# A graph network's gathers on GpSimd: one set in 64 fetched row by row by SyncE, pads left out, and the last layer's scores laid by TensorE

## The chip, the cores and the metric

The kernel runs on one core of a Trainium2 chip. The metric is the device time of one execution in microseconds. Five engines work beside each other, each with its own instruction stream, and meet through semaphores: TensorE (PE in the profile), VectorE (DVE), ScalarE (ACT), GpSimd (POOL) and SyncE (SP). A DMA is issued by SyncE, ScalarE or GpSimd and carried out by the core's 16 DMA engines. SPq and ACTq in the profile are those two engines as issuers of DMAs.

## The reference, cut to what matters

12,500 nodes with 128 features, 200,000 edges (`src`, `dst`), sorted by `dst`. Four layers one after the other, each followed by a layer norm over the features:

```python
def _mean_aggregate(x, src, dst, n):                 # layer 0 uses it twice (SAGE1, SAGE2)
    summed = segment_sum(x[src], dst, n)
    cnt = segment_sum(ones, dst, n)
    return summed / maximum(cnt, 1.0)[:, None]
x = layernorm(x + relu(sage(relu(sage(x)))))         # sage: aggr @ W_l + b + x @ W_r
aggr = segment_sum(x[src], dst, n)                   # layer 1 (GIN), then two batch norms
feat = concatenate([x[dst], x[src] - x[dst]])        # layer 2 (EDGE)
out = segment_max(feat @ W.T + b, dst, n)
Wh = h @ W                                           # layer 3 (GAT), row = src, col = dst
e = exp(-leaky_relu(Wh[row] @ a_src + Wh[col] @ a_dst, 0.2))
h_prime = segment_sum(e[:, None] * Wh[col], row, n) / segment_sum(e, row, n)[:, None]
x = layernorm(x + elu(h_prime))
```

So there are five passes over all edges, and each fetches a row of 128 numbers (130 in the last) for every edge.

## The kernel before, in words

**Walks.** A pass over the edges is a walk: SAGE1, SAGE2, GIN, EDGE, GAT (`q` = 0 to 4). The edges are padded to 196 chunks of 1,024, the pads pointing at a node row that is not a result; an edge's place in a chunk is partition `p` and set `j` (8 sets of 128 edges). The last chunk holds 320 edges and 704 pads.

**The ring.** `ring` holds 4 chunks (`RING`), 8 sets each. A lap is four chunks, a walk 49 laps. GpSimd fetches a set with one indirect DMA (`gather_chunk`, L467): 128 rows of the walk's table in HBM, by the 128 indices in `idx_ring`. That is 8 gathers a chunk, 1,568 a walk, 7,840 in the five walks, and 98 more that pick up results after the edge walk (L509). Before it fills a place again it waits until TensorE has finished the steps of the chunk that was there: `steps_to`, read into a register, tells how many, and `steps_done` counts them (L481 to L489). Before a walk it waits until the table of that walk has been stored.

**SyncE** loops over the chunks (`feed_gathers`): `announce` waits until a chunk's gathers have landed and raises `chunks_here` (L342), then `stage_idx` issues the DMA of the indices for the chunk four further on (L336; L332 in the edge walk). In the edge walk it also loads the segment starts (L390) and stores the maxima (L397). Its own program begins with some 30 loads of samples, keys and constants (L328).

**TensorE** does `step(k, buf)` for k = 0 to 294 (`STEPS`): one block of 128 nodes meets one chunk of edges. It reads the chunk's number into a register, waits for the announcement and for the one-hot matrices, and adds up eight matmuls (two passes each) in PSUM (L523). VectorE makes the one-hot of a step (L1100) and adds the PSUM result to `acc` (L1112). A chunk takes one and a half steps on average. In the last third of the SAGE and GIN walks the dense work of finished blocks stands between the steps.

**GAT.** Edges are sorted again by source while SAGE1 runs (`sorted_dram`, packed words with row and column). Before the GAT walk SyncE loads all words at once into `work` (L328, "words_loaded"), VectorE takes the columns and the keys out of them (L1620), and the indices go to `col_dram`. ScalarE loads the 12,544 source scores from `p_dram`, spread over all 128 partitions of `Y` (L965), and in each step copies the 128 scores of the step's block to a PSUM bank (`lay_p`, L980), two steps ahead. VectorE multiplies the one-hot with them (L1156), sums (L1161), adds the gathered rows' part (L1163), ScalarE takes the exponential (L970) and multiplies the one-hot's eight sets by it (`weigh`, L973), and then TensorE does the step.

Of the kernel before, what the change touches and what calls it, by code (L numbers as in the profile page):

```python
# [17 lines left out]
P = 128  # L18
# [3 lines left out]
J = 8  # L22
# [13 lines left out]
Q = J // HALVES  # L36
LAPS = CHUNKS // RING
ROW = D + 2
G = 2
# [11 lines left out]

SAGE1, SAGE2, GIN, EDGE, GAT = range(5)

WALKS_BEFORE = {SAGE1: 0, SAGE2: 1, GIN: 2, GAT: 3}
# [74 lines left out]
def gnn(nc, A, out):  # L129
# [4 lines left out]
    with ExitStack() as ctx:  # L134
        def sb(name, shape, dt=fp32):
            return ctx.enter_context(nc.sbuf_tensor(name, shape, dt))
# [44 lines left out]
        samp = sb("samp", [P, 2], i32)  # L181
        sampf = sb("sampf", [P, 2])
        srow = sb("srow", [1, CHUNKS], i32)
        chunk_at = sb("chunk_at", [1, 2, STEPS], i32)
# [77 lines left out]
        def as_chunks(v):  # L262
# [3 lines left out]
            samples_loaded keys_loaded edges_loaded marks_loaded consts_loaded iotas ready_consts sort_out sort_in  # L266
            sort_flipped sort_turned sorted_out counted_mm tables_mm tabled src_tables_mm src_tabled chunks_here onehot_ready steps_done acc_done
            dve_chain act_chain pool_turn degrees_ready starts_ready starts_out w_own w_mean hot_free squared z_stats_out own_mixed own_out x2_out inv_ready var_ready root_ready first_words first_idx_ready words_loaded words_ready sorted_samples
# [12 lines left out]

        idx_src = {q: by_chunk(A["src"]) for q in (SAGE1, SAGE2, GIN)}
        idx_src[GAT] = by_chunk(col_dram)
        table = {SAGE1: A["x"], SAGE2: h1_rows, GIN: x1_rows, EDGE: z_rows, GAT: wh_rows}

        def settle(engine):
# [39 lines left out]
        def _(sp):  # L326
# [11 lines left out]

            def announce(q, r, lap):

                sp.wait_ge(gathered[r], 16 * J * (q * LAPS + lap + 1))
                sp.sem_inc(S["chunks_here"], 1)  # L342

            def feed_gathers(q):
# [11 lines left out]
            first_idx(SAGE1)  # L356
            dst = A["dst_before"][1:EDGES + 1]
            firsts = dst.rearrange("(c e) -> c e", e=CHUNK)
# [17 lines left out]
            load(eps1[:, :], A["eps"].partition_broadcast(P), "consts_loaded")  # L376
            feed_gathers(SAGE1)
# [4 lines left out]
            feed_gathers(SAGE2)  # L382

            first_idx(GIN)
            feed_gathers(GIN)

# [72 lines left out]
        @block.gpsimd  # L459
        def _(pool):  # L460
            pool.iota(iota_i[:, :], [[1, STEPS]], base=0, channel_multiplier=0).then_inc(S["iotas"], 1)
            pool.iota(part_i[:, :], [[1, 1]], base=0, channel_multiplier=1).then_inc(S["iotas"], 1)

            def gather_chunk(q, r):
                cols = ROW if q == GAT else D
                for j in range(J):
                    pool.indirect_dma_start(  # L467
                        ring[:, r * J + j, 0:cols], None, table[q],
                        bass.IndirectOffsetOnAxis(idx_ring[:, r, j:j + 1], 0)).then_inc(gathered[r], 16)

            def gathers(q):
                for r in range(RING):
                    if q != GAT:
                        pool.wait_ge(idx_here[r], 16 * (q * LAPS + 1))
                    gather_chunk(q, r)
                if q != EDGE:
                    pool.wait_ge(S["src_tabled" if q == GAT else "tabled"], 2)
                with pool.Fori(1, LAPS) as lap:
                    for r in range(RING):
                        pool.wait_ge(idx_here[r], 16 * (q * LAPS + lap + int(q != GAT)))  # L480
                        if q == EDGE:  # L481

                            pool.wait_ge(row_stored[r], 16 * HALVES * lap)
                        else:

                            side = int(q == GAT)
                            n = pool.value_load(steps_to[0:1, side, ds((lap - 1) * RING + r, 1)],  # L487
                                                min_val=1, max_val=STEPS)
                            pool.wait_ge(S["steps_done"], n + WALKS_BEFORE[q] * STEPS)  # L489
                        pool.sem_inc(S["pool_turn"], 1)  # L490
                        gather_chunk(q, r)
# [29 lines left out]
        def _(pe):  # L521
# [12 lines left out]
            def walk(q, between=None):  # L534
# [3 lines left out]
                def step(k, buf):  # L538
                    c = pe.value_load(chunk_at[0:1, side, ds(k, 1)], min_val=0, max_val=CHUNKS - 1)
                    pe.wait_ge(S["chunks_here"], c + (q * CHUNKS + 1))  # L540

                    if q == GAT:
                        pe.wait_ge(S["weights_ready"], k + 1)
                    else:
                        pe.wait_ge(S["onehot_ready"], k + (base + 1))
                    for j in range(J):
                        last = mm(ps[:, buf, 0:D + 1], onehot[:, buf, j, :],
                                  ring[:, ds((c & (RING - 1)) * J + j, 1), 0:D + 1]
                                  .rearrange("p o f -> p (o f)"),
                                  start=j == 0, stop=j == J - 1)  # L550
                    last.then_inc(S["steps_done"], 1)

                step(0, 0)
# [174 lines left out]
            path_sum(S["src_tables_mm"])  # L728
            pe.wait_ge(S["src_tabled"], 2)
            walk(GAT)  # L730

# [4 lines left out]
        def _(act):  # L736
# [238 lines left out]

            def lay_p(k, n):

                c = act.value_load(chunk_at[0:1, 1, ds(k, 1)], min_val=0, max_val=CHUNKS - 1)
                b = (k - c).with_bounds(min_val=0, max_val=ACC_BLOCKS - 1)
                nc.scalar.copy(ps[:, P_BANK + n % 3, 0:P], Y[:, ds(b * P, P)]).then_inc(S["p_laid"], 1)  # L980

            act.wait_ge(S["src_tabled"], 2)
            act.wait_ge(S["p_loaded"], 16)
            act.wait_ge(S["y_padded"], 1)
            for k in range(2):
                lay_p(k, k)
            weigh(0, 0)
            lay_p(2, 2)
# [49 lines left out]
            for k in range(6 * GAT_LOOP + 1, STEPS):  # L1038
                weigh(k, k)
                if k < STEPS - 2:  # L1040
                    lay_p(k + 2, k + 2)
                last_third(k)
# [12 lines left out]
        def _(dve):  # L1055
# [540 lines left out]
            with dve.Fori(0, LOTS // 2 - 1) as i:  # L1596
# [21 lines left out]
                          ).then_inc(S["p_row"], 1)  # L1618
            dve.wait_ge(S["words_loaded"], 16)
            v.tensor_scalar(words_dst, words, (1 << DST_SHIFT) - 1, None, ALU.bitwise_and).then_inc(S["words_ready"], 1)  # L1620
# [55 lines left out]
```

## Time and profile before

| | |
|---|---|
| median of 3 runs | 10324.57 us (10321.64 to 10325.45) |
| the profiled execution | 10321.93 us, its span 10320.1 us |
| granted TensorE clock, mean | 0.665 of 2.4 GHz |
| GpSimd | 7511.5 us busy (73%) |
| TensorE | 4965.7 us busy (48%) |
| VectorE | 4069.3 us busy (39%) |
| ScalarE | 1741.1 us busy (17%) |
| HBM traffic | 71 GB/s over the span |

Busy is the time in which an engine's own unit works; register, branch, semaphore and DMA-issuing instructions do not count. A gather is one GpSimd instruction (DMA_INDIRECT) that writes the descriptors; the rows land later. A wait is idle time of an engine, with what ended it; "issue" is idle time in which it waited for nothing that the profile shows.

### The profile page before, as it was taken

What the parts mean: (1) busy time and instruction counts of PE and PEld (TensorE: products, weight loads), DVE (VectorE), ACT (ScalarE), POOL (GpSimd) and SP (SyncE); (2) the same over time, 40 slices, a digit from 0 to 9 for tenths busy, and PEclk for the clock granted to TensorE, in tenths of its full rate; (3) what the DMA queues carried; (4) which work ended last, traced back from release to release, by engine and by line L of the source; (5) the groups of instructions that cost most, each with busy time, mean ns of one, the idle gap of its engine ahead of it and who ended that gap; (6) DMA issues with size and microseconds to landing.
All of it is one profiled execution on the core that took longest, in us unless ns stands there. A gap on an engine that the chain in (4) does not pass through costs nothing. (4 is left out here: it accounts for less than half of the span.)

```text
span 10320.1 us, 117642 instructions
## 1 busy us (share of the span) xinstructions
PE 4965.7 (48%) x25243; PEld 4601.9 (45%) x25244; DVE 4069.3 (39%) x6469; ACT 1741.1 (17%) x4842; POOL 7511.5 (73%) x7945
## 2 busy tenths in 40 slices
PE   4455466544444665444445553333333144444555
PEld 4444455544444554444444443333333134444444
DVE  4555522322222443222223332222222566666777
ACT  0111111100000110000000121111111034444566
POOL 7777777777777777777777627777777557777776
PEclk7666677766666776666667755566656576666666
DMA  4222222222222222222222225555555242222222
GB/s 95 54 53 54 56 63 63 58 53 53 53 53 54 64 64 54 53 53 53 53 53 54 51 66 131 132 133 132 132 131 132 69 86 54 54 54 54 54 65 63
DMA packets 814680, 736.42 MB, mean 71 GB/s; under 512 B 384100, under 2 KB 661531, under 8 KB 814011
## 3 DMA queue, kind: packets, MB, share of 16 engines
q0 software_dynamic: 254016, 522.34, 20.9%
q1 hardware_dynamic: 480480, 161.83, 6.9%
q10 hardware_dynamic: 79936, 49.08, 1.6%
q8 instruction: 140, 2.29, 0.1%
q14 instruction: 108, 0.88, 0.0%
HBM read 595.62 MB, written 137.01 MB: 71 GB/s over the span
## 5 line engine op out<-in xcount | busy, mean ns | idle before, releaser
L523 PE MATMUL ps<-ring,onehot 128*128 x18880 | 3683.4, 377 | 3826.1 <-SPq L342 2729.9
L523 PEld LDWEIGHTS ps<-ring,onehot 128*128 128x128 f32 x18880 | 3469.0, 285 | 4023.8 <-issue 4023.6
L467 POOL DMA_INDIRECT ring<-z_rows,idx_ring x1568 | 1479.4, 944 | 660.5 <-issue 476.9
L467 POOL DMA_INDIRECT ring<-wh_rows,idx_ring x1568 | 1481.0, 945 | 595.5 <-issue 474.5
L467 POOL DMA_INDIRECT ring<-x_rows,idx_ring x1568 | 1479.4, 943 | 495.5 <-issue 477.3
L467 POOL DMA_INDIRECT ring<-h_rows,idx_ring x1568 | 1479.5, 944 | 493.4 <-issue 477.6
L467 POOL DMA_INDIRECT ring<-in_x,idx_ring x1568 | 1486.0, 948 | 479.1 <-issue 476.0
L1100 DVE SCALAR_TENSOR_TENSOR onehot<-key,first_node,ps 128x1024 f32<-128x1024 f32 x1180 | 1508.4, 1279 | 685.2 <-issue 658.5
L1112 DVE TENSOR_TENSOR acc<-acc,ps 128x129 f32 x1178 | 336.7, 286 | 3212.5 <-PE ps L523 3210.3
L1559 DVE TENSOR_TENSOR_SCAN work<-onehot,work,ps 128x1024 f32<-128x1024 bf16 x195 | 457.7, 2347 | 1454.5 <-PE ps L526 1454.5
L526 PE MATMUL ps<-ident,ring 128*128 128x128 f32 x1568 | 385.8, 427 | 1208.6 <-SPq L342 1208.6
L526 PEld LDWEIGHTS ps<-ident,ring 128*128 128x128 f32 x1568 | 307.5, 223 | 1268.8 <-SPq L342 1252.8
L973 ACT ACTIVATE onehot<-onehot,work 128x128 f32<-128x128 f32 x2360 | 721.3, 388 | 9.7
L526 PE MATMUL ps<-ident,work 128*128 128x128 f32 x1862 | 447.8, 396 | 163.5 <-DVE work L1265 162.7
L927 ACT COPY ring<-ps 128x1024 f32<-128x1024 f32 x196 | 198.7, 1014 | 1737.5 <-PE ps L526 1737.5
L526 PEld LDWEIGHTS ps<-ident,work 128*128 128x128 f32 x1862 | 381.6, 219 | 164.3 <-DVE work L1265 163.3
L1156 DVE TENSOR_TENSOR work<-onehot,ps 128x1024 f32<-128x1024 f32 x295 | 360.3, 1221 | 69.4 <-DVE onehot L1100 68.8
L1161 DVE TENSOR_REDUCE work<-work 128x8 f32<-128x1024 f32 x295 | 357.2, 1211 | 0.1
L862 ACT COPY Y<-ps 128x128 f32<-128x128 f32 x98 | 26.0, 265 | 1903.3 <-PE ps L526 1903.3
L769 ACT ACTIVATE work<-acc,inv 128x128 f32<-128x128 f32 x196 | 78.7, 402 | 1444.2 <-DVE acc L1112 1347.4
L830 ACT COPY ps<-Y 128x1024 f32<-128x1024 f32 x157 | 162.4, 1035 | 807.4 <-DVE Y L1373 481.7
L773 ACT COPY work<-ps 128x256 f32<-128x256 f32 x196 | 72.9, 372 | 969.7 <-PE ps L526 964.2
(180 smaller groups left out, 3208.9 us busy)
## 6 DMA issues: line engine op xcount, KB each, us to landing
max_rows<-ring SPq DMA_DIRECT2D x392, 256.0 KB, 4.0
onehot<-starts_dram SPq DMA_DIRECT2D x196, 256.0 KB, 3.7
ring<-in_x,idx_ring POOLq DMA_INDIRECT x1568
ring<-h_rows,idx_ring POOLq DMA_INDIRECT x1568
ring<-x_rows,idx_ring POOLq DMA_INDIRECT x1568
ring<-z_rows,idx_ring POOLq DMA_INDIRECT x1568
ring<-wh_rows,idx_ring POOLq DMA_INDIRECT x1568
idx_ring<-in_src SPq DMA_DIRECT2D x784, 4.0 KB
```

Of the source, the lines that this page charges most:

```text
L467: pool.indirect_dma_start(ring[:, r * J + j, 0:cols], None, table[q], bass.IndirectOffsetOnAxis(idx_ring[:, r, j:j + 1], 0)).then_inc(gath ...
L523: return nc.tensor.matmul(o, lhsT, rhs, start=start, stop=stop)
L526: return nc.tensor.transpose(o, a, ident[:, :])
L769: nc.scalar.mul(fed_b[:, b % 2, 0, :], acc[:, b, 0:D], inv[:, b:b + 1]).then_inc(fed[n], 1)
L830: nc.scalar.copy(halves(sort_ps, stage)[:, :, 1, :], halves(tile, stage)[:, :, 1, :]).then_inc(S["sort_in"], 1)
L927: nc.scalar.copy(ring[:, r * J:(r + 1) * J, 0:D], ps[:, BACK_BANK:BACK_BANK + 2, :].rearrange("p a (j f) -> p (a j) f", f=D)).then_inc(S[" ...
L973: last = nc.scalar.mul(at, at, score[:, n % 3, j:j + 1])
L1100: return c, v.scalar_tensor_tensor(out=onehot[:, buf, :, :], in0=wide(key[:, ds(c * J, J)], P), scalar=first_node[:, ds(block_of(k, c), 1) ...
L1112: v.tensor_tensor(to, to, ps[:, buf, 0:D + 1], ALU.add).then_inc(S["acc_done"], 1)
L1156: up(v.tensor_tensor(products, onehot[:, buf, :, :], ps[:, P_BANK + buf, 0:P].unsqueeze(1).to_broadcast([P, J, P]), ALU.mult))
L1161: link(v.tensor_reduce(score[:, buf, :], products, mybir.AxisListType.X, ALU.add))
L1559: v.tensor_tensor_scan(out=maxT[:, a, :], data0=starts_b[:, a, :], data1=rowsT[:, a, :], initial=-BIG if first else maxT[:, 1 - a, J * P - ...
```

## The change

1. `feed_helped` takes the place of `feed_gathers` in SAGE1, SAGE2 and GIN. Two laps (8 chunks, 64 sets) are a pair, 24 pairs and a last lap make the walk. Of the last set of the pair's last chunk the 128 rows are fetched by SyncE, with one DMA for each row, into one of two new places behind the ring; the row numbers come from a new input `help_src` through `help_idx` into registers, up to 20 at a time, and the rows are issued in seven batches behind seven announcements of the pair. GpSimd gathers 7 sets in that chunk. TensorE works out the place of set 7 from the chunk's number.
2. The edges of the last chunk are laid set by set (inputs `src_placed`, `dst_placed`), so that the pads fill whole sets; 3 sets are gathered there in place of 8, in EDGE 4. The GAT words of the last chunk have a load of their own.
3. In GAT `lay_p` moves from ScalarE to TensorE: a matmul of one row of ones with 128 scores, three steps ahead, after the scores of the step and before the wait for its weights. `Y` gets the scores in one partition only.

```diff
+HELPED = (SAGE1, SAGE2, GIN)
+PAIR = 2 * RING
+PAIRS = LAPS // 2
+HELP_SLOT = RING * J
+HELP_BATCHES = (20, 20, 20, 20, 20, 16, 12)
...
-        ring = sb("ring", [P, RING * J, ROW])
+        ring = sb("ring", [P, HELP_SLOT + 2, ROW])
...
+            def stage_help(m):
+                sp.dma_start(help_idx[0:1, :], A["help_src"][ds(m, 1), :]).then_inc(S["help_here"], 16)
+
+            def help_rows(q, m, slot, first, n):
+
+                _, nodes = nc.values_load_multi_w_load_instructions(
+                    help_idx[0:1, first:first + n], engines=[mybir.EngineType.SP])
+                for i, node in enumerate(nodes):
+                    p = first + i
+                    sp.dma_start(ring[p:p + 1, HELP_SLOT + slot, 0:D],
+                                 table[q][ds(node.with_bounds(min_val=0, max_val=NODES - 1), 1), :]
+                                 ).then_inc(S["helped"], 16)
+
+            def feed_helped(q):
+
+                before = HELPED.index(q) * PAIRS
+
+                def pair(m, slot, more=True):
+                    sp.wait_ge(S["help_here"], 16 * m + 16 * (before + 1))
+                    settle(sp)
+                    done = 0
+                    for i in range(PAIR):
+                        lap, r = 2 * m + i // RING, i % RING
+                        if i == PAIR - 1:
+                            sp.wait_ge(S["helped"], 16 * P * m + 16 * P * (before + 1))
+                            settle(sp)
+                        announce(q, r, lap, pair=(m, i // RING))
+                        stage_idx(q, r, (lap + 1) * RING + r)
+                        if i < len(HELP_BATCHES):
+                            help_rows(q, m, slot, done, HELP_BATCHES[i])
+                            done += HELP_BATCHES[i]
+                        if i == len(HELP_BATCHES) - 1 and more:
+                            stage_help(m + 1)
...
-            load(as_chunks(words), by_place, "words_loaded")
+            load(as_chunks(words)[:, 0:CHUNKS - 1, :], by_place[:, 0:CHUNKS - 1, :], "words_loaded")
+            with nc.allow_non_contiguous_dma(reason="last chunk set by set"):
+                load(as_chunks(words)[:, CHUNKS - 1, :],
+                     sorted_dram[EDGES - CHUNK:EDGES, :].rearrange("(j p) o -> p (j o)", p=P), "words_loaded")
...
-            def gather_chunk(q, r):
+            def gather_chunk(q, r, sets=J):
                 cols = ROW if q == GAT else D
-                for j in range(J):
+                for j in range(sets):
...
+                if q in HELPED:
+                    with pool.Fori(0, PAIRS - 1) as m:
+                        for i in range(PAIR):
+                            refill(i % RING, 2 * m + (1 + i // RING), J - 1 if i == RING - 1 else J)
...
+                for r in range(RING - 1):
+                    refill(r, LAPS - 1)
+                refill(RING - 1, LAPS - 1, last_sets(q))
...
+                    at = (c & (RING - 1)) * J
                     for j in range(J):
+                        place = at + j
+                        if j == J - 1 and q in HELPED:
+
+                            far = ((c & (PAIR - 1)) + 1) >> 3
+                            place = (at + (J - 1) + far + (far & (c >> 3))).with_bounds(min_val=0, max_val=HELP_SLOT + 1)
...
+                def lay_p(k, buf, ready=None):
+
+                    c = pe.value_load(chunk_at[0:1, 1, ds(k, 1)], min_val=0, max_val=CHUNKS - 1)
+                    b = (k - c).with_bounds(min_val=0, max_val=ACC_BLOCKS - 1)
+                    if ready is not None:
+                        pe.wait_ge(S["scores_ready"], ready)
+                    mm(ps[:, P_BANK + buf, 0:P], ones[0:1, :], Y[0:1, ds(b * P, P)]).then_inc(S["p_laid"], 1)
...
+                    with pe.Fori(0, (STEPS - 4) // 3) as i:
+                        for n in (1, 2, 3):
+                            lay_p(3 * i + (n + 3), n % 3, ready=3 * i + (n + 1))
+                            step(3 * i + n, n % 3)
...
-            act.dma_start(Y[:, 0:NODES], p_dram.partition_broadcast(P)).then_inc(S["p_loaded"], 16)
+            act.dma_start(Y[0:1, 0:NODES], p_dram.rearrange("(o n) -> o n", o=1)).then_inc(S["p_loaded"], 16)
...
-                    lay_p(6 * i + (n + 2), n + 2)
```

## Rows read from the trace of the kernel before

**Rows 1.** The page: the span, and the busy time of the engines.
```profile
span 10320.1 us, 117642 instructions
PE 4965.7 (48%) x25243; PEld 4601.9 (45%) x25244; DVE 4069.3 (39%) x6469; ACT 1741.1 (17%) x4842; POOL 7511.5 (73%) x7945
```
**Rows 2.** By windows, L467 alone: SAGE2 and EDGE; busy, clock, DMA share, GB/s.
```profile
1982.00:3939.00 1957.00, 1479.17 (x1568) 0.68 0.23 56
...
6097.00:8054.00 1957.00, 1478.87 (x1568) 0.60 0.51 131
```
**Rows 3.** GpSimd's waits: us in total, times, longest.
```profile
POOL ring L467 <- PE ps L523: 28.3, 16, 22.0
```
**Rows 4.** Timeline of SyncE, static loads: start us, us.
```profile
22.88 0.43 SPq L328 DMA_DIRECT2D w_r<-in_W_r  x1
...
28.10 0.29 SPq L328 DMA_DIRECT2D sage_bias<-in_biases  x1
...
8338.53 0.29 SPq L328 DMA_DIRECT2D samp<-sorted_dram  x1
```
**Rows 5.** Timeline of SyncE, DMAs with addresses in registers, each seen alone.
```profile
6608.70 0.56 SPq L397 DMA_DIRECT2D max_rows<-ring  x1
...
6609.46 0.55 SPq L397 DMA_DIRECT2D max_rows<-ring  x1
...
1007.38 0.33 SPq L336 DMA_DIRECT2D idx_ring<-in_src  x1
```
**Rows 6.** Timeline at the end of SAGE2; idle time before and its releaser in brackets.
```profile
3938.28 1.28 DVE L1100 SCALAR_TENSOR_TENSOR onehot<-key,first_node,ps 128x1024 f32<-128x1024 f32 x1 [0.78 <-issue]
...
3942.06 3.67 PE L523 MATMUL ps<-ring,onehot 128*128 x16 [2.56 <-SPq L342]
```
**Rows 7.** Timeline inside SAGE1: two steps of TensorE in a row.
```profile
1017.38 5.20 PE L523 MATMUL ps<-ring,onehot 128*128 x32 [6.15 <-SPq L342]
```
**Rows 8.** Timeline at the end of SAGE1.
```profile
1969.34 3.58 PE L523 MATMUL ps<-ring,onehot 128*128 x16 [2.70 <-SPq L342]
...
1974.04 1.95 PE L523 MATMUL ps<-ring,onehot 128*128 x16
...
1982.23 0.95 POOL L467 DMA_INDIRECT ring<-h_rows,idx_ring  x1 [15.82 <-DMA h_rows<-Y]
```
**Rows 9.** The chain that ended last, where it leaves GpSimd.
```profile
10280.29 2.56 DMA ring<-wh_rows,idx_ring
```
**Rows 10.** Timeline at the ends of GIN and EDGE.
```profile
5916.79 2.05 PE L523 MATMUL ps<-ring,onehot 128*128 x16 [3.33 <-SPq L342]
...
8058.48 1.97 PE L526 MATMUL ps<-ident,ring 128*128 128x128 f32 x8 [8.90 <-SPq L342]
```
**Rows 11.** The start of GAT: timeline, and the page's row of the spread.
```profile
8303.59 0.38 SPq L328 DMA_DIRECT2D work<-sorted_dram  x1
8304.01 34.81 SPq L328 DMA_DIRECT2D samp<-sorted_dram  x2
...
8308.84 0.35 ACTq L965 DMA_DIRECT2D Y<-p_dram  x1
...
8340.34 0.98 DVE L1620 TENSOR_SCALAR onehot<-work 128x1568 int32<-128x1568 int32 x1 [35.49 <-DMA work<-sorted_dram]
...
8372.41 0.94 POOL L467 DMA_INDIRECT ring<-wh_rows,idx_ring  x1 [22.02 <-PE ps L523]
...
Y<-p_dram ACTq DMA_DIRECT2D x1, 6272.0 KB, 20.3
```
**Rows 12.** Timeline of SyncE at the kernel's start.
```profile
4.57 13.19 SPq L328 DMA_DIRECT2D Y<-in_dst_before  x4
17.81 5.03 SPq L328 DMA_DIRECT2D w_l<-in_W_l  x1
```
**Rows 13.** Timeline: ScalarE's weights in GAT, a one-row matmul in SAGE1.
```profile
8369.82 2.44 ACT L973 ACTIVATE onehot<-onehot,work 128x128 f32<-128x128 f32 x8
...
1965.51 0.48 PE L523 MATMUL ps<-sage_bias,ones 1*128 1x128 f32 x2
```

More of the change, by code:

```diff
@@ L52 @@
 SAGE1, SAGE2, GIN, EDGE, GAT = range(5)
+HELPED = (SAGE1, SAGE2, GIN)
[3 more added lines that the diff above has]
+HELP_BATCHES = (20, 20, 20, 20, 20, 16, 12)
+assert sum(HELP_BATCHES) == P and len(HELP_BATCHES) < PAIR and LAPS == 2 * PAIRS + 1 and RING == 4 and J == 8
 WALKS_BEFORE = {SAGE1: 0, SAGE2: 1, GIN: 2, GAT: 3}
@@ L182, in gnn @@
         sampf = sb("sampf", [P, 2])
+        help_idx = sb("help_idx", [1, P], i32)
         srow = sb("srow", [1, CHUNKS], i32)
@@ L280, in gnn, with last_sets, sets_of_walk, sets_to @@
             for w in ("fed", "turned", "copied", "mixed", "used", "stored"))
-        idx_src = {q: by_chunk(A["src"]) for q in (SAGE1, SAGE2, GIN)}
+        idx_src = {q: by_chunk(A["src_placed"]) for q in (SAGE1, SAGE2, GIN)}
         idx_src[GAT] = by_chunk(col_dram)
         table = {SAGE1: A["x"], SAGE2: h1_rows, GIN: x1_rows, EDGE: z_rows, GAT: wh_rows}
+        def last_sets(q):
+            return LAST_HALVES * Q if q == EDGE else LAST_SETS
+        def sets_of_walk(q, r):
+            if r < RING - 1:
+                return J * LAPS
+            return J * LAPS - (J - last_sets(q)) - (PAIRS if q in HELPED else 0)
+        def sets_to(q, r, lap):
+            before = sum(sets_of_walk(w, r) for w in range(q))
+            if isinstance(lap, int) and lap == LAPS - 1:
+                return before + sets_of_walk(q, r)
+            return before + J * (lap + 1)
         def settle(engine):
@@ L337, in stage_idx, with announce @@
                              ).then_inc(idx_here[r], 16)
-            def announce(q, r, lap):
-                sp.wait_ge(gathered[r], 16 * J * (q * LAPS + lap + 1))
-                sp.sem_inc(S["chunks_here"], 1)
+            def announce(q, r, lap, pair=None):
+                if pair is not None and r == RING - 1:
+                    m, k = pair
+                    to = (2 * J - 1) * m + (sets_to(q, r, k) - k)
+                else:
+                    to = sets_to(q, r, lap)
+                sp.wait_ge(gathered[r], 16 * to)
+                sp.sem_inc(S["chunks_here"], 1)
@@ new lines, in feed_helped @@
+            def feed_helped(q):
[16 more added lines that the diff above has]
+                            stage_help(m + 1)
+                stage_help(0)
+                with sp.Fori(0, PAIRS // 2 - 1) as i:
+                    for slot in range(2):
+                        pair(2 * i + slot, slot)
+                pair(PAIRS - 2, 0)
+                pair(PAIRS - 1, 1, more=False)
+                for r in range(RING):
+                    announce(q, r, LAPS - 1)
@@ L477, in gathers, with refill @@
                     pool.wait_ge(S["src_tabled" if q == GAT else "tabled"], 2)
-                with pool.Fori(1, LAPS) as lap:
-                    for r in range(RING):
[L480 to L491, printed above, removed]
+                def refill(r, lap, sets=J):
+                    pool.wait_ge(idx_here[r], 16 * (q * LAPS + lap + int(q != GAT)))
+                    if q == EDGE:
+                        pool.wait_ge(row_stored[r], 16 * HALVES * lap)
+                    else:
+                        side = int(q == GAT)
+                        n = pool.value_load(steps_to[0:1, side, ds((lap - 1) * RING + r, 1)],
+                                            min_val=1, max_val=STEPS)
+                        pool.wait_ge(S["steps_done"], n + WALKS_BEFORE[q] * STEPS)
+                    pool.sem_inc(S["pool_turn"], 1)
+                    gather_chunk(q, r, sets)
+                if q in HELPED:
+                    with pool.Fori(0, PAIRS - 1) as m:
+                        for i in range(PAIR):
+                            refill(i % RING, 2 * m + (1 + i // RING), J - 1 if i == RING - 1 else J)
+                    for r in range(RING):
+                        refill(r, LAPS - 2, J - 1 if r == RING - 1 else J)
+                else:
+                    with pool.Fori(1, LAPS - 1) as lap:
+                        for r in range(RING):
+                            refill(r, lap)
+                for r in range(RING - 1):
+                    refill(r, LAPS - 1)
+                refill(RING - 1, LAPS - 1, last_sets(q))
             gathers(SAGE1)
```

46 lines of the change are left out of this document (26 added, 20 removed).

## The prediction

> **What bounds the kernel now.** I read the page first. GpSimd is busy 7511.5 us of 10320.1, far ahead of TensorE and VectorE [rows 1]. The view by windows then says that it is the bound throughout: between the first and the last gather of a walk, 1,568 gathers stand in 1957.00 us, 1.248 us each (0.94 of work, 0.30 to the next), with the DMA engines at 0.23 of their time and equally at 0.51 in the edge walk [rows 2]. So a gather costs GpSimd 1.248 us whatever the traffic. The waits confirm it: in the five walks GpSimd waits for TensorE 28.3 us in all, 22.0 of them once [rows 3]. Outside the walks it stands idle where the next walk's table is not yet written. Two kinds of time can be won: gathers taken out inside a walk (1.248 us each), and a chain shortened where GpSimd waits.
>
> **The help.** A pair of laps is 8 chunks, 64 gathers; SyncE takes one of them over, 24 times in each of three walks: 72 gathers, 72 x 1.248 = 89.9 us, if SyncE keeps up. A pair then takes GpSimd 63 x 1.248 = 78.6 us, and in that time SyncE must issue 128 one-row DMAs. No row shows such a DMA with its address in a register, so I bound it. The issue: a one-descriptor load took 0.29 us and a 67-descriptor one 0.29 [rows 4]; with 128 descriptors it took 0.43 back to back [rows 4] and 0.33 alone with its address in a register [rows 5]. I take 0.29, because the number of descriptors is that of the first row. The register work between: two stores with addresses in registers started at 6608.70 and 6609.46, the first took 0.56, so 0.20 passed between [rows 5]. The row numbers: the code asks for up to 20 in one call. VectorE's idle time before a one-hot, which contains one such register load with arithmetic and more, is 0.78 [rows 6]; once per batch this is at most 0.04 a row, once per row 0.78. I take 0.04, since the call is per batch. A row then costs 0.29 + 0.20 + 0.04 = 0.53, lower bound 0.49, upper bounds 0.67 (issue 0.43) and 1.27 (a load each). Per pair: 128 x 0.53 = 67.8; eight announcements, each with its index load, at 0.20 + 0.33 + 0.05 = 0.58 [rows 5], 4.6; the list of the next pair 0.5; the wait for the last row to land about 2.6, as a gather lands 2.56 after its issue ends [rows 9]. Sum 75.5 us against 78.6: it fits with 3 us to spare, and 128 rows break it from 0.55 a row.
>
> What is late meanwhile. Behind a batch of 20 rows stands the next announcement. 20 x 0.53 + 0.58 = 11.2 us of work for a chunk of 9.98 makes SyncE 1.2 us later each chunk, some 6 after five; the batches of 16 and 12 give it back. Behind an announcement stands TensorE, and behind it GpSimd's gather three chunks on: 3 x 9.98 - 2.56 = 27.4 us after a chunk has landed GpSimd wants its place back, and TensorE needs 5.2 for two steps, up to 8 or 9 where a step waits for VectorE [rows 7]. Some 18 us are to spare: 6 late cost nothing. Only the start of the first walk is tight: SyncE comes to it only after its constant loads, of which that at 28.10 is one of the last [rows 4], with two chunks landed already, and works them off at 11.2; I put 1 us there, bounds 0 and 5. TensorE's place arithmetic for set 7 hides under the wait in a step, except in the few steps at the end of a walk: 1.5 us over three walks, bounds 0 and 3.
>
> The Trainium skill ("DMA: Bandwidth & Descriptors", section "Why a DMA increments its semaphore by 16 and not by 1") gives 512 sequencer cycles for one DMA instruction on earlier generations, which at its 1.2 GHz for SyncE is an estimated 0.43 us; it speaks against this change. The 128-descriptor rows at 0.43 agree with it, the 0.29 and 0.33 rows do not, and the measurement decides; with 0.43 the sum comes out as in the first rival.
>
> **The pads.** In the last chunk 5 of 8 gathers go in four walks and 4 in the edge walk: 24 x 1.248 = 30.0 us at most. They count only as far as the end of each walk waits for the last chunk.
> - Walk 1: TensorE's step at 1969.34 waits 2.70 us for the announcement [rows 8], the chain from there to the stores and the next gather at 1982.23 has no slack. With the chunk 6.2 earlier the step starts as soon as the one before it and its interleaved work are done, 2.7 earlier; as TensorE has not stood idle, it also runs nearer to the 1.95 us of the next step than to 3.58 [rows 8]. Together 4.2, of 6.2 possible.
> - Walk 2: wait 2.56, step 3.67 against 1.95 [rows 6, 8], one-hot ready at 3939.56, so 2.5 + 1.1 = 3.6.
> - Walk 3: wait 3.33 [rows 10]; 3.0.
> - Edge walk: wait 8.90 [rows 10] against 5.0 saved: 4.7.
> - Last walk: the chain of what ended last leaves GpSimd at 10280.29, which is the landing of the chunk before the last [rows 9], and after that VectorE's steps set the pace while the last chunk lands beside them. 0.
>
> Sum 15.5, bounds 5 and 25.
>
> **The start of the last walk.** ScalarE no longer spreads the scores of 12,544 nodes to 128 partitions; one row is loaded and TensorE lays it with a one-row matmul. Now the sorted words are asked for at 8303.59 and used at 8340.34, 35.5 us later, and SyncE's next load is stuck 34.81 us behind them [rows 11]. The same shape, in four loads at the kernel's start, was issued in 13.19 us and let the next load through 5.03 later, 18.3 us in all [rows 12]. What is different is the 6272 KB of the spread, issued at 8308.84, in the middle [rows 11]. Without it I expect the words some 17 us earlier (the separate load of the last chunk, 1024 words of 4 bytes, gives about 1 back): 16. GpSimd waits 22.02 us for the first step of this walk [rows 11], so all 16 count, and 22 is the most. Lower bound 0, if something else holds the queue.
>
> Inside the last walk TensorE gets a register load and a one-row matmul more per step. Such a matmul took 0.48 for two passes and a register load 0.78 with all around it [rows 6, 13]: 1.26 us per step. It stands before the wait for the weights, which come at least 2.44 us after the scores it waits for (ScalarE's eight multiplications) [rows 13], so it is hidden. Without the cover: 295 x 1.26 = 372 us on TensorE, but 1957 us over 295 steps is 6.6 a step against 3.8 + 1.3 = 5.1. Nothing. ScalarE is relieved of one copy a step and is not on the path.
>
> **The sum.** -89.9 - 15.5 - 16 + 1 + 1.5 = -118.9. The profiled execution took 10321.93 us: 10203.0. The median of the runs lies 2.6 above it: 10205.7.
>
> **The rivals.**
> 1. SyncE's issue costs 0.43 a row. Then a row is 0.67, a pair 128 x 0.67 + 7.7 = 93.5 us against 78.6, SyncE is the bound from the second pair on and TensorE and GpSimd follow it. Each walk loses 24 x 14.9 = 358 less the 18 us of room, three walks 1020 against the -118.9: 11,226 us. It ends slower. It decides above 0.55 a row; at 0.575 (81.3 a pair, 3 x (24 x 2.7 - 18) = 140) it has eaten the gain. For it: the 0.43 rows with their 128 descriptors; against it: 0.29 and 0.33.
> 2. One register load for every row, up to 0.78: a row 1.27, a pair 170; 3 x (24 x 91.6 - 18) - 119 = some 6400 more, 16,700 us at the upper bound; at half that load a row is 0.88, a pair 120, and it ends near 13,100. The trace has no load of several numbers, so nothing excludes it but the one call in the code.
> 3. SyncE is just over its budget, a row at 0.56 or 0.57: 0.7 to 2.0 us too much a pair, the room of 18 us absorbs most of it, 0 to 90 us lost: 10,206 to 10,296.
> 4. The rows of SyncE, all in the queue beside the gathers, slow something else (the gathers themselves, or the landing they wait for). The edge walk at twice the DMA share with the same 1.248 speaks against it. With 0.02 us more per gather in three walks, 94 us: about 10,300.
> 5. The change does not do what it says: the rows land too late and GpSimd waits at each pair. 2 us a pair would be 144: 10,350.
>
> **Chances.** Forecast 0.70; rival 1 0.11; rival 2 0.05; rival 3 0.08; rival 4 0.03; rival 5 0.03. The forecast's own range: all at their best -89.9 - 25 - 22 = -137, so 10,187; all at their worst -89.9 - 5 - 0 + 5 + 3 = -87, so 10,238. With rival 3 and part of 4 it holds 8 in 10: 10,183 to 10,300. Rivals 1 and 2 and half of 5 are slower (0.18), 0.02 lies within 0.2% (about 21 us, what a measurement of this kernel can tell from no change), 0.80 is faster.
>
> **What would show it.** Right: 7,938 - 96 = 7,842 gathers at the same 1.248; SyncE's row DMAs 0.5 us apart, 128 in under 79 us; few waits of GpSimd for TensorE inside the first three walks; GpSimd's wait before the last walk's fifth chunk about 6 us in place of 22.02; the sorted words used some 19 us after they are asked for. Wrong: rows 0.6 us or more apart, SyncE without idle time, GpSimd's waits for TensorE growing from pair to pair; or the sorted words as late as now.

## The result

The changed kernel takes 10,199.91 us (10,196.44 to 10,200.31) against 10,324.46 us of the kernel before, measured beside it (10,321.64 to 10,325.45), four runs each: a ratio of 0.988, 95% interval 0.9866 to 0.9894. It is faster by 124.6 us; the prediction was 10,205.7, 118.9 us faster.

The page of the changed kernel, the two rows that answer to [rows 1]:

```profile
span 10197.9 us, 150658 instructions
PE 5133.4 (50%) x25833; PEld 4712.4 (46%) x25834; DVE 4069.1 (40%) x6469; ACT 1689.2 (17%) x4546; POOL 7419.4 (73%) x7849
```

GpSimd has 96 instructions fewer and is 92 us less busy. Of the 33,000 instructions that came in, 28,500 are SyncE's: the row DMAs and the register work around them.

By windows, the gathers (L546) of the second walk and of the edge walk, as in [rows 2] (us, busy time and count, granted clock, DMA share, GB/s):

```profile
1949.00:3871.00 1922.00, 1452.33 (x1539) 0.69 0.23 58
5997.00:7950.00 1953.00, 1475.61 (x1564) 0.60 0.51 131
```

1,922 us over 1,539 gathers is 1.249 us each, against 1.248 before, in a walk with 3,072 row DMAs beside them. SyncE's rows don't slow the gathers by more than 0.001 us.

What GpSimd waited for (us in total, times, longest), where [rows 3] had 28.3, 16 and 22.0:

```profile
POOL ring L546 <- PE ps L616: 24.6, 55, 6.5
POOL ring L546 <- DMA x_rows<-X: 20.6, 1, 20.6
POOL ring L546 <- DMA h_rows<-Y: 20.0, 1, 20.0
```

The longest wait for TensorE is 6.5 where it was 22.0; the forecast was about 6. The gaps before the second and third walk are longer than before (20.0 against 15.82 of [rows 8], 20.6 against 18.0). A gap is counted from a walk's last gather. With the pads left out that gather ends five gathers (6.2 us) earlier, and what the next table does not come earlier by is added to the gap.

SyncE's timeline inside SAGE1, two batches of rows, each behind the index load of an announcement:

```profile
1004.04 0.36 SPq L364 DMA_DIRECT2D idx_ring<-in_src_placed  x1
1006.00 8.42 SPq L386 DMA_DIRECT2D ring<-in_x  x20
1014.69 0.36 SPq L364 DMA_DIRECT2D idx_ring<-in_src_placed  x1
1016.42 6.44 SPq L386 DMA_DIRECT2D ring<-in_x  x16
```

The register load and the row DMA of SAGE2 by line (duration in ns: least, median and most; then the first and last start in us):

```profile
L382 SPq TENSOR_LOAD <-help_idx x504: 937/1387/1637, 32.4 to 5772.7; - x168
...
L386 SPq DMA_DIRECT2D ring<-h_rows x3072: 224/228/294, 1963.3 to 3836.8; - x192
```

A row DMA takes 0.228 us. Twenty of them stand in 8.42 us, so they start (8.42 - 0.23) / 19 = 0.43 us apart; the median over all is 0.412. Ahead of a batch of 20 stands one load of 20 registers, 1.387 us, 0.07 a row. With the 0.412, a row costs 0.48 us.

Timeline at the ends of the walks, as [rows 6, 8 and 10]. In SAGE1: the two steps of the last full chunk and the first of the last chunk; in SAGE2 and GIN: the two steps of the last full chunk; in the edge walk the last wait; and the next gather behind SAGE1 and behind the edge walk.

```profile
1927.48 3.80 PE L616 MATMUL ps<-ring,onehot 128*128 x16 [3.76 <-SPq L375]
...
1933.37 3.65 PE L616 MATMUL ps<-ring,onehot 128*128 x16
...
1938.15 1.95 PE L616 MATMUL ps<-ring,onehot 128*128 x16
...
1949.43 0.94 POOL L546 DMA_INDIRECT ring<-h_rows,idx_ring  x1 [20.01 <-DMA h_rows<-Y]
...
3868.89 3.67 PE L616 MATMUL ps<-ring,onehot 128*128 x16 [5.18 <-SPq L375]
...
3873.68 1.95 PE L616 MATMUL ps<-ring,onehot 128*128 x16
...
5810.90 3.75 PE L616 MATMUL ps<-ring,onehot 128*128 x16 [5.93 <-SPq L375]
...
5814.94 1.95 PE L616 MATMUL ps<-ring,onehot 128*128 x16
...
7952.82 1.97 PE L619 MATMUL ps<-ident,ring 128*128 128x128 f32 x8 [2.57 <-SPq L375]
...
7964.59 0.94 POOL L602 DMA_INDIRECT ring<-max_rows,pick_idx  x1 [14.72 <-issue]
```

In the first three walks no step waits for the last chunk any more; the wait has moved one chunk up, to the last full one, which leaving out pads does not bring earlier.

Timeline at the start of GAT, as [rows 11]:

```profile
8197.71 18.32 SPq L356 DMA_DIRECT2D work<-sorted_dram  x2
...
8202.89 0.25 ACTq L1086 DMA_DIRECT2D Y<-p_dram  x1
...
8218.33 0.98 DVE L1726 TENSOR_SCALAR onehot<-work 128x1568 int32<-128x1568 int32 x1 [19.57 <-DMA work<-sorted_dram]
...
8250.41 0.94 POOL L546 DMA_INDIRECT ring<-wh_rows,idx_ring  x1 [6.51 <-PE ps L616]
```

The words are used 20.6 us after they are asked for, where it was 36.7 (forecast: 19).

**Where the 122.2 us between the two spans lie.** The 87 gathers missing in SAGE1, SAGE2 and GIN (72 helped, 15 of pads) shorten them by 37.0, 35.7 and 35.6 = 108.3. The three gaps behind them give back 4.2, 2.7 and 2.4 = 9.3. The edge walk with its end is 6.4 shorter, the wait at the start of GAT 15.5. That is 120.9; the remaining 1.3 lies in small differences of the other stretches. The last walk gives nothing: it issues 5 gathers less, and the time from its last gather to the end grew from 28.9 to 35.1.

### The profile page after: what moved, and what is told of

The parts are those of the page before. It is cut to its first block and busy times, and to the rows that moved or that the text cites. A ratio compares the mean times of both kernels' runs of the same rounds, so it can differ in the third digit from the quotient of the medians.

```text
span 10197.9 us, 150658 instructions
## 1 busy us (share of the span) xinstructions
PE 5133.4 (50%) x25833; PEld 4712.4 (46%) x25834; DVE 4069.1 (40%) x6469; ACT 1689.2 (17%) x4546; POOL 7419.4 (73%) x7849
## 5 line engine op out<-in xcount | busy, mean ns | idle before, releaser
L546 POOL DMA_INDIRECT ring<-z_rows,idx_ring x1564 | 1475.6, 943 | 661.5 <-issue 476.5
L546 POOL DMA_INDIRECT ring<-wh_rows,idx_ring x1563 | 1475.7, 944 | 578.0 <-issue 473.6
L546 POOL DMA_INDIRECT ring<-x_rows,idx_ring x1539 | 1452.1, 944 | 489.8 <-issue 464.3
L546 POOL DMA_INDIRECT ring<-h_rows,idx_ring x1539 | 1452.3, 944 | 489.1 <-issue 463.6
L546 POOL DMA_INDIRECT ring<-in_x,idx_ring x1539 | 1457.5, 947 | 470.5 <-issue 464.0
L616 PE MATMUL ps<-Y,ones 1*128 x590 | 191.8, 416 | 349.1 <-DVE work L1271 340.0
L616 PEld LDWEIGHTS ps<-Y,ones 1*128 1x128 f32 x590 | 120.6, 253 | 414.4 <-issue 411.2
```

The costliest lines, as they stand in the source:

```text
L546: pool.indirect_dma_start(ring[:, r * J + j, 0:cols], None, table[q], bass.IndirectOffsetOnAxis(idx_ring[:, r, j:j + 1], 0)).then_inc(gath ...
L616: return nc.tensor.matmul(o, lhsT, rhs, start=start, stop=stop)
```

## The experiments

"Before" is the kernel before, run on the same chip as the kernel it is compared with; its median was between 10,323.7 and 10,330.5 us, so differences are given against the run beside each.

**The parts alone.** The first three are the changed kernel with two of its three parts taken out, but all three keep the last chunk's edges where the changed kernel has them, set by set. First the help alone: the pads are fetched, and ScalarE lays the scores as before.

```diff
-LAST_SETS = -(-IN_LAST // P)
-LAST_HALVES = -(-IN_LAST // (CHUNK // HALVES))
+LAST_SETS = J
+LAST_HALVES = HALVES
...
-                def lay_p(k, buf, ready=None):
...
-            act.dma_start(Y[0:1, 0:NODES], p_dram.rearrange("(o n) -> o n", o=1)).then_inc(S["p_loaded"], 16)
+            act.dma_start(Y[:, 0:NODES], p_dram.partition_broadcast(P)).then_inc(S["p_loaded"], 16)
```

> SyncE's rows alone; the pads are fetched again and ScalarE lays the scores as before. My account: the 72 gathers taken off GpSimd are worth 72 x 1.248 = 89.9 us and nothing of it is lost, since SyncE's pair stays below 78.6 us: 10,235 us against 10,324.5 of before. Rival: part of the help is only visible because the other two parts make room for it (late announcements at the walks' ends, the start of the last walk); then the gain alone is 70 us or less, 10,255 or more.

Measured: 10,246.18 us (10,243.35 to 10,246.40), ratio 0.9925 (0.9909 to 0.9942). That is 77.5 less than before, 12 short of 89.9, between the account and its rival.

The pads alone: no help, and ScalarE lays (the hunks of the laying are those above, left out here).

```diff
-HELPED = (SAGE1, SAGE2, GIN)
+HELPED = ()
...
-            feed_helped(SAGE1)
+            feed_gathers(SAGE1)
```

> Only the pads of the last chunk are left out (24 gathers fewer); GpSimd fetches all other sets, ScalarE lays the scores. My account: only what the end of each walk waits for counts, about 2 + 4 + 4 + 6 + 0 = 16 us: 10,308.5 us. Rival: every gather left out counts with 1.248 us, 30 us: 10,294.5. Second rival: the ends wait for other work, 0 to 5 us: 10,320 or more.

Measured: 10,306.64 us (10,304.43 to 10,308.64), ratio 0.9984 (0.9974 to 0.9993), 17.0 less than before. As expected.

The laying alone: no help, and the pads are fetched.

```diff
-HELPED = (SAGE1, SAGE2, GIN)
+HELPED = ()
...
-LAST_SETS = -(-IN_LAST // P)
+LAST_SETS = J
```

> TensorE lays the last layer's scores and Y gets them in one partition; pads are fetched and GpSimd does all gathers. My account: the words of the last walk are no longer held up by the spread load, GpSimd's wait of 22.0 us before its fifth chunk there falls to about 6.5: minus 16 us, 10,308.5. Rival: TensorE's extra register load and matmul in each step slow the last walk: 10,315 or more although the wait falls. The loads of the last chunk's words set by set stay in, about plus 1 us.

Measured: 10,317.60 us (10,314.35 to 10,319.72), ratio 0.9994 (0.9984 to 1.0004). Only 6.1 less than before, which the interval does not tell from no change, and 10 short of 16, although its timeline shows the wait at the start of GAT gone down as in the changed kernel (22.02 before):

```profile
3946.06 3.81 PE L616 MATMUL ps<-ring,onehot 128*128 x16 [5.05 <-SPq L375]
...
8364.01 0.94 POOL L546 DMA_INDIRECT ring<-wh_rows,idx_ring  x1 [5.82 <-PE ps L616]
```

So two of the three parts alone brought some 10 us less than their terms, and the sum of the three, 100.6, is 24 short of the whole. The missing time is in the gaps ahead of the walks, whose sums are given below. The first row above shows one of them: TensorE's step for the last chunk of SAGE2 waits 5.05, not 2.56 as in [rows 6].

**What the laid-out last chunk does.** Both kernels have the last chunk laid set by set and yet fetch its pads. All pads point at one row, so the last five sets fetch the same row 128 times each. In the kernel before, the pads lay spread over the eight sets, 88 in each. Three kernels take this apart: the help and the laying again, with the edges where the kernel before has them, and the laying with pads that fetch different rows.

```diff
     def placed(a):
-        return np.concatenate([a[:-CHUNK], a[-CHUNK:].reshape(J, P).T.reshape(-1)])
+        return a
...
-        "src_placed": placed(np.concatenate([src, pad])),
+        "src_placed": placed(np.concatenate([src, np.arange(len(pad), dtype=src.dtype)])),
```

(The first hunk is that of the two kernels without the new places, the second that of the third.)

> SyncE fetches its set of 64 row by row in the first three walks, and nothing else: the last chunk's edges stay where the kernel before has them, all pads are fetched, and the last layer's words are loaded as before. If the 12 us that the help alone fell short of its 72 x 1.248 = 89.9 us came from the laid-out last chunk, whose last sets each fetch one pad row 128 times: 10,324.5 - 89.9 = 10,235, and the idle time ahead of the second and third walk stays near 16 and 18 us. If the help itself costs at the ends of the walks: 10,246 again, with those gaps near 18 and 21 us.

Measured: 10,237.86 us (10,237.54 to 10,240.52) against 10,330.49 before, ratio 0.9911 (0.9895 to 0.9928): 92.6 less.

> TensorE lays the last layer's scores and the spread load of the words is gone, and nothing else: the last chunk's edges stay where the kernel before has them. If the 10 us that the laying alone fell short of its 16 us came from the laid-out last chunk with its pads fetched: 10,324.5 - 16 = 10,308, and the gaps ahead of the walks are those of the kernel before. If the laying itself gives some of it back: 10,317 again.

Measured: 10,312.60 us (10,309.55 to 10,315.19) against 10,330.49, ratio 0.9983 (0.9973 to 0.9993): 17.9 less.

> The laying alone with the laid-out last chunk, all pads fetched, but the pads of a set fetch different rows in place of one row 128 times. It changes what the pads add to a row that is no result. If many reads of one row are what is slow: the packets of the last gathers are back near 0.25 us, the last gather lands some 1.7 us after it is issued, the gaps ahead of the walks are 9 to 10 us shorter in sum, and the time is 10,308. If the row they fetch doesn't matter and the order of the edges does: 10,317 as before.

Measured: 10,310.24 us (10,308.95 to 10,313.14) against 10,330.49, ratio 0.9982 (0.9972 to 0.9992): 20.3 less. TensorE's step for SAGE2's last chunk, in the same view as above, waits 2.04 us in place of 5.05:

```profile
3941.02 3.69 PE L616 MATMUL ps<-ring,onehot 128*128 x16 [2.04 <-SPq L375]
```

The DMA view shows why. It is taken over the same stretch, 3935 to 3942 us, in which SAGE2's last gathers are issued and land; packets, MB and the time that they took, as a share of 16 engines. First the kernel before:

```profile
q0 software_dynamic: 160, 0.33, 26.1%
```

The laying alone, one pad row fetched:

```profile
q0 software_dynamic: 140, 0.31, 63.6%
```

The same with different rows:

```profile
q0 software_dynamic: 158, 0.32, 16.5%
```

A packet of the gathers' queue took 7 x 16 x 0.636 / 140 = 0.51 us with one row, 0.12 us with different ones, and 0.18 in the kernel before. In the middle of the same walk of the kernel before (2500 to 3500 us), where there are no pads, it is 0.13; so it is the one row that is slow, and not the different rows, which here follow each other, that are fast. The last gather lands later for it: the index load behind its announcement comes 5.2 us after the last gather's end (3940.68 to 3945.88) against 1.6 with different rows (3939.28 to 3940.84), and 2.6 in the kernel before (3939.32 to 3941.88).

The traces' gaps before the second, third and edge walk in sum: 216.2 us before; 226.2 and 226.0 with the help and the laying alone; 217.7 and 219.4 without the new places; 213.1 with different rows. The expected 9 to 10 us shorter came out as 13 (226.0 to 213.1).

**Inside the changed kernel.** The last pair does the same with all parts of the change in, both on one chip. The first hunk is in both, the second only in the one with different rows:

```diff
-LAST_SETS = -(-IN_LAST // P)
+LAST_SETS = J
...
-        "src_placed": placed(np.concatenate([src, pad])),
+        "src_placed": placed(np.concatenate([src, np.arange(len(pad), dtype=src.dtype)])),
```

> The changed kernel with all pads fetched again: the last chunk stays laid set by set, GpSimd fetches all of its 8 sets, and the pads all fetch one row. If what leaving the pads out brings is the walk ends' 16 us and, besides, the slow reads of one row 128 times (10 to 14 us, as the laying alone with one pad row and with different rows showed): 10,199.9 + 16 + 12 = 10,228. If it is the number of gathers alone: 10,216.

> The same, with the pads fetching different rows, which changes what they add to a row that is no result. If the one row is what is slow: 10,216, some 12 us below the same kernel with one pad row, and TensorE's wait for the last chunk near 2 us in place of 5. If the row does not matter: no difference between the two.

Measured, one pad row: 10,236.88 us (10,235.85 to 10,238.94), ratio 0.9911 (0.9894 to 0.9927); different rows: 10,220.39 us (10,218.47 to 10,221.60), ratio 0.9894 (0.9877 to 0.9910); before 10,329.0 beside both. They are 16.5 us apart, with no overlap, where 12 were expected. GpSimd's waits ahead of the walks, first with one row:

```profile
POOL ring L546 <- DMA z_rows<-onehot: 186.9, 1, 186.9
...
POOL ring L546 <- DMA x_rows<-X: 22.2, 1, 22.2
POOL ring L546 <- DMA h_rows<-Y: 20.6, 1, 20.6
```

and with different rows:

```profile
POOL ring L546 <- DMA z_rows<-onehot: 182.4, 1, 182.4
...
POOL ring L546 <- DMA x_rows<-X: 16.7, 1, 16.7
POOL ring L546 <- DMA h_rows<-Y: 14.8, 1, 14.8
```

15.8 of the 16.5 us stand in these three gaps. Not all of it is the landing. At the end of SAGE1 the index load behind the announcement comes 4.7 us after the last gather's end with one row and 1.6 with different rows, 3.1 of the 5.8 us there. Most of the rest is TensorE's: its first two steps of the last chunk took 3.81 and 3.53 us with one row, 3.22 and 1.95 with different ones, at a mean granted clock of 0.71 against 0.91 in the two gaps.

Against the kernel before, the one with different rows is 108.6 us faster and the changed kernel 124.6: leaving the pads out is worth 16.0 more there. With one row it would be 92.1, and leaving them out worth 32.5.

**The start of GAT.** The changed kernel with one line back: the scores are again spread over 128 partitions, though TensorE reads one.

```diff
-            act.dma_start(Y[0:1, 0:NODES], p_dram.rearrange("(o n) -> o n", o=1)).then_inc(S["p_loaded"], 16)
+            act.dma_start(Y[:, 0:NODES], p_dram.partition_broadcast(P)).then_inc(S["p_loaded"], 16)
```

> The changed kernel, but the scores are again loaded to all 128 partitions (6272 KB in place of 49 KB); TensorE still lays them from partition 0. My account: the gain at the start of the last walk came from that load alone, so the sorted words are again used some 35 us after they are asked for, GpSimd waits about 22 us before the fifth chunk, and the time is 10,200 + 16 = 10,216. Rival: the gain came from ScalarE being freed, or from TensorE laying earlier: 10,200 to 10,202, with the wait still near 6.5 us.

Measured: 10,215.67 us (10,212.97 to 10,217.41), ratio 0.9897 (0.9880 to 0.9914), 15.8 more than the changed kernel. Its timeline has SyncE stuck again, and GpSimd's wait is back at 23.0:

```profile
8193.99 34.33 SPq L356 DMA_DIRECT2D work<-sorted_dram  x1
```

The whole gain there is the spread's. That TensorE lays the scores costs nothing: with the spread in both, the last walk takes 1,976.8 us from its first gather to its last here, and the same 1,976.8 with the pads alone, where ScalarE lays.

Up to the last walk this kernel is the changed kernel, so its trace also shows how far two executions of one code differ at the end of SAGE1. The step that took 3.65 us above (1933.37) and the gap behind it are here:

```profile
1931.71 1.95 PE L616 MATMUL ps<-ring,onehot 128*128 x16
...
1946.05 0.94 POOL L546 DMA_INDIRECT ring<-h_rows,idx_ring  x1 [16.96 <-DMA h_rows<-Y]
```

By windows, with the granted clock behind TensorE's busy time, 1933 to 1937 of the changed kernel and 1930 to 1934 of this one:

```profile
1933.00:1937.00 4.00, 4.00 (x21) 0.51 0.12 23
...
1930.00:1934.00 4.00, 4.00 (x32) 1.00 0.17 30
```

In both, TensorE had waited 3.8 to 3.9 us for the chunk and begun at a clock of 0.50, the lower of its two levels (1.2 GHz). In this execution the clock was at the upper level (2.4 GHz) for the second step; in the changed kernel's it was not, and the gap is 3.1 us longer. So a difference of 3 us in this gap between two traces says nothing of the kernels.

**How near SyncE is to its limit.** For one row in four, a quarter of it is fetched a second time, into a spare place: 160 row DMAs a pair.

```diff
+                    if p % 4 == 0:
+                        sp.dma_start(pair_ring[p:p + 1, :, :].rearrange("p a j -> p (a j)").bitcast(fp32),
+                                     table[q][ds(node.with_bounds(min_val=0, max_val=NODES - 1), 1), 0:RING * J]
+                                     ).then_inc(S["helped"], 16)
```

> The changed kernel, and SyncE issues 32 more row DMAs in each pair, a quarter of a row each to a tile that nothing reads then (the result is unchanged). In the changed kernel rows are 0.41 us apart and SyncE works about 69.5 us of the 78.6 of a pair. My account: 69.5 + 32 x 0.41 = 82.7 us a pair, SyncE is the bound from then on, 4.1 us a pair over; about 18 us of room are used up once in each walk: 3 x (24 x 4.1 - 18) = 241, so 10,441 us, with GpSimd's waits for TensorE growing in all three walks. Without the room: 10,495. Rival: issuing engines overlap and the pair's rows are not the bound: 10,200 to 10,230.

Measured: 10,403.48 us (10,399.68 to 10,406.56), ratio 1.0079 (1.0062 to 1.0095). The side is the expected one; the time is 38 us below the expected 10,441, half a microsecond a pair. Pairs follow each other at 82.0 us, so SyncE's work for a pair of the changed kernel is 82.0 - 32 x 0.41 = 69 us, against 63 x 1.248 = 78.6 of GpSimd. GpSimd's waits for TensorE:

```profile
POOL ring L550 <- PE ps L620: 262.3, 185, 5.8
```

In the trace the three walks are 79.1, 61.9 and 61.1 us longer than in the changed kernel, from first gather to last. Without any room it would be 24 x 3.3 = 79: the second and third walk absorb 17 to 18 us, the first none.

**One register load a row.** The same 128 rows a pair, with each row's number loaded by itself.

```diff
-                _, nodes = nc.values_load_multi_w_load_instructions(
-                    help_idx[0:1, first:first + n], engines=[mybir.EngineType.SP])
-                for i, node in enumerate(nodes):
+                for i in range(n):
                     p = first + i
+                    _, (node,) = nc.values_load_multi_w_load_instructions(
+                        help_idx[0:1, p:p + 1], engines=[mybir.EngineType.SP])
```

> The changed kernel with one register load for each row in place of one for 20 rows. A load of 20 took 1.39 us (0.07 a row). If a load of one number costs about 0.33 us with its gap, a row is 0.41 + 0.33 = 0.74 and a pair 128 x 0.74 + 8 = 103 us against 78.6: 3 x (24 x 24 - 18) = 1680 us more, about 11,880. This is the prediction's second rival at its real price. Rival: a load costs by the number it brings (0.07 each), then nothing changes, 10,200.

Measured: 14,065.85 us (two runs, 14,061.54 and 14,070.15), ratio 1.3626 (1.3599 to 1.3653). Far slower than expected; the register load's row shows why:

```profile
L384 SPq TENSOR_LOAD <-help_idx x9216: 425/494/1421, 31.2 to 9664.8; - x197
```

0.494 us for one number, a row every 0.96, a pair every 132.7. Three walks at 24 x (132.7 - 78.6) = 1,298 more are 3,895 over the changed kernel's 10,200, 14,095 us, less the room.

**A version that beats both.** ScalarE fetches one set more, set 6, in the first 16 pairs of SAGE2 and GIN, with the same code as SyncE; two more places behind the ring take it. To make room in SBUF the kernel also lays `edge_bias` and the two index lists into parts of other tiles.

```diff
+HELPED_TOO = (SAGE2, GIN)
+TOO_PAIRS = 16
...
+            def help_too(q):
...
+                        for i, node in enumerate(nodes):
+                            p = done + i
+                            act.dma_start(ring[p:p + 1, HELP_SLOT + 2 + slot, 0:D],
+                                          table[q][ds(node.with_bounds(min_val=0, max_val=NODES - 1), 1), :]
+                                          ).then_inc(S["too_helped"], 16)
```

> The changed kernel, and ScalarE, idle in the first two thirds of SAGE2 and GIN, fetches one more set of each of the first 16 pairs of these two walks row by row, in two more places: 32 gathers fewer. My account: minus 32 x 1.248 = 39.9 us, 10,160 us, and SyncE's rows stay 0.41 us apart. Rival: the rows of SyncE and ScalarE meet (same DMA engine, same path of issue), SyncE's rows come 0.5 us or more apart and SyncE becomes the bound: 10,200 or more.

Measured: 10,163.09 us (10,160.67 to 10,165.84), ratio 0.9844 (0.9828 to 0.9861): 36.8 us below the changed kernel, of 32 x 1.248 = 39.9. ScalarE's row DMA costs what SyncE's does:

```profile
L1017 ACTq DMA_DIRECT2D ring<-h_rows x2048: 228/229/542, 1962.6 to 3184.1; - x187
```

## Why the prediction was right, and where it was not

- **The bound.** Right. The help without the new places takes 92.6 us off where 72 x 1.248 = 89.9 were put down, and gathers keep their price beside the rows (1.249).
- **A row of SyncE.** The mechanism was right, but the sizes were off in both directions, and that they partly cancelled in the sum was luck. The issue was put at 0.29, from a static load, and took 0.228; the register numbers were put at 0.04 a row, taken from a load of one register, and cost 0.07, since a load of 20 takes 1.387 and not 0.78. 0.48 in all against 0.53, just under the lower bound of 0.49. The pair of 75.5 us was 69 in truth: 10 us to spare and not 3. The first four pairs of SAGE1 took 71 to 76 us, SyncE catching up.
- **Rivals 1, 3, 4 and 5.** None came. A row DMA issued in 0.228 us, where rival 1 needs 0.43. The Trainium skill ("DMA: Bandwidth & Descriptors", section "Why a DMA increments its semaphore by 16 and not by 1") gives 512 sequencer cycles for a DMA instruction of previous generations, an estimated 0.43 us at 1.2 GHz. The rows here differ from it, and the measurement decides. Rival 3's threshold was tested from above by the second fetch for one row in four: SyncE does become the bound there, and the room in the second and third walk was 17 to 18 us, as the 18 of the prediction.
- **Rival 2** was kept away by the one call in the code. Had it been otherwise, 14,066 us: between the two times given, since a load of one number is 0.494 and the row 0.96.
- **The start of SAGE1** was put at 1 us and cost nothing: the first walk is as much shorter as the missing gathers. The 1.5 us of TensorE's place arithmetic were not measured by themselves; 92.6 against 89.9 leaves no room for them.
- **The pads.** The total came out near, 15.9 us in the changed kernel's trace against 15.5, but the parts did not, so that it came so near is in part luck. SAGE1: 2.0, not 4.2. The step that the prediction meant, the first of the last chunk, did run at 1.95 (1938.15) in place of 3.58. What it had no term for is the step before, which took 3.65 at a granted clock of 0.51 (1933.37) and 1.95 in the kernel before (1963.41). That belongs to the execution: in the trace with the spread kept, with the same code, it took 1.95, and SAGE1 gives 5.1; with the pads alone it gives 4.8. SAGE2: 3.6, as put. GIN: 3.9 for 3.0. Edge: 6.4 for 4.7, more than the 5.0 of the gathers left out. Last walk: 0, as put. The sum is 18.8 in the trace with the spread kept and 17.3 in that of the pads alone, whose runs measured 17.0. The prediction also counted a pad only as part of a gather to be issued, and not by what it fetches. At the end of SAGE2 the kernel before, with 88 pads in each set, has a packet at 0.18 us against 0.12 with different rows, and its last gather lands 1.0 us later (2.6 against 1.6). Whether that costs the kernel before time is not shown clear of the spread: the three gaps sum to 216.2, 217.7 and 219.4 with the pads in their old places and to 213.1 and 213.8 with different rows, but one of them alone moves by 3 us between executions.
- **The start of GAT.** Right: 15.5 in the trace and 15.8 in the run with the spread back, against 16.
- **The sum.** -118.9 was forecast and -124.6 measured. The help and the laying without the new places and the pads alone measured -92.6, -17.9 and -17.0, -127.5 in sum; the 2.9 us between are less than the runs of one kernel lie apart (3.0 to 9.8 us).

What stays open: why the edge walk gives 1.4 us more than the gathers left out, what makes up the longer tail of the last walk, and how often the clock at the end of SAGE1 is at the lower level for two steps and not for one.

## What to carry to other kernels

When a queue's descriptor writing is the bound, an idle sequencer can take over a fixed share of the rows; what decides is the price of one row on that sequencer, register load included, and whether it is loaded in batches. Don't point padding at one row: give it distinct rows, or don't fetch it. Before a part is measured alone, see what the other parts had taken away; here a data layout that only makes sense together with leaving the pads out cost the help 15 us (77.5 against 92.6) and the laying 12 (6.1 against 17.9). And before a few microseconds in one trace are explained, look at a second trace of the same code.

## What the runs showed of the hardware that was not expected

- Many reads of one row of 512 bytes from HBM side by side are slow: 0.51 us a packet against 0.12 with different rows and 0.13 in the middle of a walk, and the last gather lands 3.6 us later.
- A register load is 0.494 us for one number and 1.387 for twenty. The Trainium skill ("DMA: Bandwidth & Descriptors", section "Latency and other measured facts") gives a floor of some 600 ns for a tensor_load. The load of one number is below it here, and the measurement decides.
- A one-row DMA with its address in a register issues in 0.228 us on SyncE and in 0.229 on ScalarE, less than the 0.29 of a static load [rows 4].
- A broadcast load of 6,272 KB on ScalarE's queue delays a load on SyncE's by 16 us (34.33 against 18.32), though it is issued 5 us after it.
- After a wait of 3.8 us TensorE began at a granted clock of 0.50, and the same code then had its next step at 0.51 in one execution and at 1.00 in another: 3.65 us against 1.95.
